# Down projection in waves of six accumulators, with x loaded by chunk and wave and chunk 2's stores held

### What does this kernel compute?

```python
dWd = ((h_lang @ Wdd.T + bdd) * 0.1).reshape(16, 128, 512)
dWu = ((h_lang @ Wdu.T + bdu) * 0.1).reshape(16, 512, 128)
down = relu(einsum('bld,bnd->bln', x, Wd + dWd) + bd)
up = einsum('bln,bdn->bld', down, Wu + dWu) + bu
return x + up
```

### What does the change do?

Six accumulators take the place of four, and the 16 batch elements go through the down projection in waves of six, six and four, each wave chunk by chunk over its accumulators. The first wave's chunks 0 to 2 are run between the `wdd` tiles of chunks 1 to 3, one matmul after each of six tiles. x is loaded by wave and chunk: the first wave between the `wdd` tiles, the second and third behind the last of them, among the `wdu` tiles. The eight `wdu` tiles of the first output chunk are generated two in the second wave, four in the third and two behind it. All four stores of output chunk 2 wait for the last tile, where two did. The loops over tiles are unrolled on all engines. The amount of data, the matmuls and the VectorE and ScalarE operations stay as they are.

```diff
@@ -30,18 +15,19 @@
 CH_TILES = TILES // DCH
 RING = 4
 GEN_BANKS = 2
-MAIN_BANKS = 4
-PAIR = BATCH // CH_TILES
-GROUP = 2 * PAIR
-HELD = 2 * GROUP
+ACC_BANKS = 6
+WAVES = [(0, 6), (6, 12), (12, 16)]
+PAIR = 2
+GROUP = 4
 DELTA_SCALE = 0.1
-assert PAIR * GEN_BANKS == MAIN_BANKS
-def build(nc, wdd, wdu, bases, small, x, out):
+def acc_bank_of_up(u):
+    return (u + BATCH) % ACC_BANKS
+def build(nc, wdd, wdu, bases, small, xw, out):
     f32 = mybir.dt.float32
     ALU = mybir.AluOpType
     ACT = mybir.ActivationFunctionType
@@ -58,7 +44,7 @@
         neck = sbuf("neck", [P, BATCH, DCH * NECK])
         wu = sbuf("wu", [P, 2, BATCH, P])
         ring = sbuf("ring", [P, RING, TILE])
-        turned = sbuf("turned", [P, 2, BANK])
+        turned = sbuf("turned", [P, GEN_BANKS, BANK])
         base = sbuf("base", [P, DIM])
         small_sb = sbuf("small_sb", [P, QUAD + 1 + DCH])
         cond_t = small_sb[:, 0:QUAD]
@@ -68,12 +54,12 @@
         raw = wu[:, 1].rearrange("p b n -> p (b n)").rearrange("p (k n) -> p k n", k=4)
         gen_ps = [ctx.enter_context(nc.psum_tensor(f"gen_ps{n}", [P, BANK], f32)) for n in range(GEN_BANKS)]
-        main_ps = [ctx.enter_context(nc.psum_tensor(f"main_ps{n}", [P, SEQ], f32)) for n in range(MAIN_BANKS)]
+        main_ps = [ctx.enter_context(nc.psum_tensor(f"main_ps{n}", [P, SEQ], f32)) for n in range(ACC_BANKS)]
         bases_loaded = sem("bases_loaded")
         small_loaded = sem("small_loaded")
         tile_loaded = [sem(f"tile_loaded{n}") for n in range(RING)]
-        x_loaded = [sem(f"x_loaded{n}") for n in range(BATCH // PAIR)]
+        x_loaded = [[sem(f"x_loaded{w}_{c}") for c in range(DCH)] for w in range(len(WAVES))]
         base_made = sem("base_made")
         generated = sem("generated")
         gen_turned = sem("gen_turned")
@@ -88,88 +74,97 @@
         @block.sync
         def _(sp):
-            def load_x(k):
-                sp.dma_start(x_sb[:, :, k * PAIR:(k + 1) * PAIR, :].rearrange("p c b l -> p c (b l)"),
-                             x[k]).then_inc(x_loaded[k], 16)
-            for s in range(RING):
-                sp.dma_start(ring[:, s, :], wdd[s]).then_inc(tile_loaded[s], 16)
-            with sp.Fori(1, TILES // RING - 1) as i:
-                for s in range(RING):
-                    sp.wait_ge(generated, (i - 1) * RING + (s + 1))
-                    sp.dma_start(ring[:, s, :], wdd[i * RING + s]).then_inc(tile_loaded[s], 16)
-            load_x(0)
-            for t in range(TILES - RING, TILES):
-                sp.wait_ge(generated, t - RING + 1)
-                sp.dma_start(ring[:, t % RING, :], wdd[t]).then_inc(tile_loaded[t % RING], 16)
-            for k in range(CH_TILES):
-                if k + 1 < BATCH // PAIR:
-                    load_x(k + 1)
-                sp.wait_ge(generated, TILES + k - RING + 1)
-                sp.dma_start(ring[:, k % RING, :], wdu[k]).then_inc(tile_loaded[k % RING], 16)
-            with sp.Fori(CH_TILES // RING, TILES // RING) as i:
-                for s in range(RING):
-                    sp.wait_ge(generated, i * RING + (TILES - RING + s + 1))
-                    sp.dma_start(ring[:, s, :], wdu[i * RING + s]).then_inc(tile_loaded[s], 16)
+            def load_x(w, c):
+                b0, b1 = WAVES[w]
+                sp.dma_start(x_sb[:, c, b0:b1, :], xw[w][c]).then_inc(x_loaded[w][c], 16)
+            def load_tile(g):
+                if g >= RING:
+                    sp.wait_ge(generated, g - RING + 1)
+                src = wdd[g] if g < TILES else wdu[g - TILES]
+                sp.dma_start(ring[:, g % RING, :], src).then_inc(tile_loaded[g % RING], 16)
+            for c in range(DCH):
+                for k in range(CH_TILES):
+                    load_tile(c * CH_TILES + k)
+                    if k == 0 and c > 0:
+                        load_x(0, c - 1)
+            load_x(0, DCH - 1)
+            load_x(1, 0)
+            load_x(1, 1)
+            load_tile(TILES)
+            load_x(1, 2)
+            load_tile(TILES + 1)
+            load_x(1, 3)
+            for c in range(DCH):
+                load_tile(TILES + 2 + c)
+                load_x(2, c)
+            for k in range(2 + DCH, TILES):
+                load_tile(TILES + k)
         @block.tensor
         def _(pe):
-            def generate(g, slot, bank, loads, refill):
-                pe.wait_ge(tile_loaded[slot], loads * 16)
-                if refill:
-                    pe.wait_ge(gen_turned, g + (1 - GEN_BANKS))
+            def generate(g):
+                pe.wait_ge(tile_loaded[g % RING], 16 * (g // RING + 1))
+                if g >= GEN_BANKS:
+                    pe.wait_ge(gen_turned, g - GEN_BANKS + 1)
                 for j in range(NQ):
-                    last = nc.tensor.matmul(gen_ps[bank][QUAD * j:QUAD * j + QUAD, :], cond_t,
-                                            ring[:, slot, j * BANK:(j + 1) * BANK], start=True, stop=True)
+                    last = nc.tensor.matmul(gen_ps[g % GEN_BANKS][QUAD * j:QUAD * j + QUAD, :], cond_t,
+                                            ring[:, g % RING, j * BANK:(j + 1) * BANK], start=True, stop=True)
                 last.then_inc(generated, 1)
+            def down(w, c, b):
+                if b == WAVES[w][0]:
+                    pe.wait_ge(weights_ready, CH_TILES * (c + 1))
+                    pe.wait_ge(x_loaded[w][c], 16)
+                if c == 0 and b >= ACC_BANKS:
+                    pe.wait_ge(relu_done, b - ACC_BANKS + 1)
+                mm = nc.tensor.matmul(main_ps[b % ACC_BANKS][:, :], neck[:, b, c * NECK:(c + 1) * NECK],
+                                      x_sb[:, c, b, :], start=(c == 0), stop=(c == DCH - 1))
+                if c == DCH - 1:
+                    mm.then_inc(down_done, 1)
+            def up(c, b):
+                u = c * BATCH + b
+                if u < ACC_BANKS:
+                    pe.wait_ge(relu_done, BATCH - ACC_BANKS + u + 1)
+                else:
+                    pe.wait_ge(out_ready, u - ACC_BANKS + 1)
+                nc.tensor.matmul(main_ps[acc_bank_of_up(u)][:, :], wu[:, c % 2, b, :], neck[:, b, :],
+                                 start=True, stop=True).then_inc(up_done, 1)
             pe.wait_ge(small_loaded, 16)
-            for g in range(RING):
-                generate(g, g, g % GEN_BANKS, 1, g >= GEN_BANKS)
-            with pe.Fori(1, TILES // RING) as i:
-                for s in range(RING):
-                    generate(i * RING + s, s, s % GEN_BANKS, i + 1, True)
-            pe.wait_ge(weights_ready, TILES)
-            for k in range(CH_TILES):
-                pe.wait_ge(x_loaded[k], 16)
-                for b in range(PAIR * k, PAIR * k + PAIR):
-                    if b >= MAIN_BANKS:
-                        pe.wait_ge(relu_done, b - MAIN_BANKS + 1)
-                    for c in range(DCH):
-                        last = nc.tensor.matmul(main_ps[b % MAIN_BANKS][:, :],
-                                                neck[:, b, c * NECK:(c + 1) * NECK], x_sb[:, c, b, :],
-                                                start=(c == 0), stop=(c == DCH - 1))
-                    last.then_inc(down_done, 1)
-                g = TILES + k
-                generate(g, g % RING, g % GEN_BANKS, g // RING + 1, True)
-            pe.wait_ge(relu_done, BATCH)
-            for c in range(DCH):
-                pe.wait_ge(weights_ready, TILES + (c + 1) * CH_TILES)
+            for c in range(DCH):
+                for k in range(CH_TILES):
+                    generate(c * CH_TILES + k)
+                    if c > 0 and 1 <= k <= ACC_BANKS:
+                        down(0, c - 1, k - 1)
+            for b in range(*WAVES[0]):
+                down(0, DCH - 1, b)
+            for c in range(DCH):
+                for b in range(*WAVES[1]):
+                    down(1, c, b)
+                if c >= 2:
+                    generate(TILES + c - 2)
+            for c in range(DCH):
+                for b in range(*WAVES[2]):
+                    down(2, c, b)
+                generate(TILES + 2 + c)
+            for k in range(2 + DCH, CH_TILES):
+                generate(TILES + k)
+            for c in range(DCH):
                 for k in range(CH_TILES):
                     if c < DCH - 1:
-                        g = TILES + (c + 1) * CH_TILES + k
-                        generate(g, g % RING, g % GEN_BANKS, g // RING + 1, True)
+                        generate(TILES + (c + 1) * CH_TILES + k)
+                    if k == 0:
+                        pe.wait_ge(weights_ready, TILES + (c + 1) * CH_TILES)
                     for b in range(PAIR * k, PAIR * k + PAIR):
-                        u = c * BATCH + b
-                        if u >= MAIN_BANKS:
-                            pe.wait_ge(out_ready, u - MAIN_BANKS + 1)
-                        nc.tensor.matmul(main_ps[u % MAIN_BANKS][:, :], wu[:, c % 2, b, :],
```

(85 more changed lines are left out.)

### What does the profiler show before the change?

The page is one execution under the profiler, slowest core; times in us unless marked ns, Lnnn a source line. Parts: engine busy times, 40 slices in busy tenths (PEclk is TensorE's granted clock), DMA queues, the critical chain, the costliest instruction groups (busy, mean ns, idle before and its releaser), DMA issues.

```text
span 263.4 us, 2523 instructions
## 1 busy us (share of the span) xinstructions
PE 206.4 (78%) x768; PEld 58.1 (22%) x768; DVE 129.0 (49%) x194; ACT 16.1 (6%) x20; POOL 0.2 (0%) x4
## 2 busy tenths in 40 slices
PE   0575666675842879999999997999778878877993
PEld 0000000000000033343333432222222222222441
DVE  0265645454550531012120123999757777667884
ACT  0000000000000004132142221000000000000000
POOL 0000000000000000000000000000000000000000
PEclk9997775766575559999999999999999999999999
DMA  6999999999999999999999843999999999996786
GB/s 257 427 424 419 425 422 422 419 424 423 422 408 427 410 415 412 415 415 410 413 414 417 358 163 124 379 403 394 419 429 424 430 424 427 425 429 272 308 355 253
DMA packets 16757, 101.81 MB, mean 386 GB/s; under 512 B 1648, under 2 KB 1648, under 8 KB 6896
## 3 DMA queue, kind: packets, MB, share of 16 engines
q1 hardware_dynamic: 13440, 83.89, 77.8%
q10 hardware_dynamic: 3312, 17.85, 16.5%
HBM read 84.95 MB, written 16.78 MB: 386 GB/s over the span
## 4 chain that ended last, share of the span: by engine, by line
DMA 48%; PE 47%; issue 2%; DVE 1%; SPq 1%; DVEq 0%
DMA ring<-wdd 27%; PE main_ps L152 22%; DMA ring<-wdu 21%; PE gen_ps L132 14%; PE main_ps L171 11%; DVE turned L185 1%; SPq L97 0%; DVE x_sb L225 0%; DVE neck L191 0%; SPq L102 0%; SPq L121 0%; DVEq L225 0%; DVEq L191 0%
## 5 line engine op out<-in xcount | busy, mean ns | idle before, releaser
L132 PE MATMUL gen_ps<-ring,small_sb 128*32 128x512 f32 x512 | 89.5, 779 | 51.2 <-DMA ring<-wdd 35.6
L185 DVE STREAM_TRANSPOSE turned<-gen_ps 128x512 f32<-128x512 f32 x64 | 45.9, 717 | 107.0 <-PE gen_ps L132 106.1
L171 PE MATMUL main_ps<-neck,wu 128*128 128x512 f32 x128 | 61.3, 612 | 0.0
L152 PE MATMUL main_ps<-x_sb,neck 128*128 128x512 f32 x128 | 59.1, 616 | 1.6 <-DVE neck L191 1.6
L225 DVE SCALAR_TENSOR_TENSOR x_sb<-main_ps,small_sb,x_sb 128x512 f32 x64 | 45.6, 744 | 1.7
L132 PEld LDWEIGHTS gen_ps<-ring,small_sb 128*32 128x32 f32 x512 | 11.3, 120 | 123.7 <-issue 62.7
L152 PEld LDWEIGHTS main_ps<-x_sb,neck 128*128 128x128 f32 x128 | 24.4, 196 | 37.2 <-issue 33.9
L171 PEld LDWEIGHTS main_ps<-neck,wu 128*128 128x128 f32 x128 | 22.3, 189 | 39.3 <-issue 23.7
L191 DVE SCALAR_TENSOR_TENSOR wu<-turned,base 128x256 f32 x32 | 19.2, 599 | 6.4 <-DVE turned L185 6.4
L191 DVE SCALAR_TENSOR_TENSOR neck<-turned,base 128x256 f32 x32 | 19.1, 596 | 4.9 <-DVE turned L185 4.9
L238 ACT ACTIVATE neck<-main_ps,small_sb 128x512 f32 x16 | 11.0, 687 | 32.7 <-PE main_ps L152 32.6
## 6 DMA issues: line engine op xcount, KB each, us to landing
ring<-wdd SPq DMA_DIRECT2D x32, 1024.0 KB, 7.9
ring<-wdu SPq DMA_DIRECT2D x32, 1024.0 KB, 13.4
x_sb<-x SPq DMA_DIRECT2D x8, 2048.0 KB, 22.3
out<-x_sb ACTq DMA_DIRECT2D x12, 1024.0 KB, 9.0
out<-x_sb ACTq DMA_DIRECT2D x7, 512.0 KB, 2.7
wu<-bases ACTq DMA_DIRECT2D x1, 1024.0 KB, 9.8
out<-x_sb ACTq DMA_DIRECT2D x2, 256.0 KB, 2.9
small_sb<-small ACTq DMA_DIRECT2D x1, 18.5 KB, 5.0
```

What stands on the lines that cost most here:

```text
L132: last = nc.tensor.matmul(gen_ps[bank][QUAD * j:QUAD * j + QUAD, :], cond_t, ring[:, slot, j * BANK:(j + 1) * BANK], start=True, stop=True)
L152: last = nc.tensor.matmul(main_ps[b % MAIN_BANKS][:, :], neck[:, b, c * NECK:(c + 1) * NECK], x_sb[:, c, b, :], start=(c == 0), stop=(c == ...
L171: nc.tensor.matmul(main_ps[u % MAIN_BANKS][:, :], wu[:, c % 2, b, :], neck[:, b, :], start=True, stop=True).then_inc(up_done, 1)
L185: nc.vector.transpose(turned[:, bank, :], gen_ps[bank][:, :]).then_inc(gen_turned, 1)
```

### How fast was the old version?

| what | before |
|---|---|
| time, median of three runs | 264.1 us (263.96 to 265.37) |
| span of the profiled execution | 263.4 us |
| TensorE busy, matmuls | 206.4 us (78%) |
| VectorE busy | 129.0 us (49%) |
| ScalarE busy | 16.1 us (6%) |
| moved by DMA | 101.81 MB, mean 386 GB/s |
| mean granted TensorE clock | 0.888 |

### Faster or slower?

New time over old: 0.9677, so faster.

| what | before | after |
|---|---|---|
| median time | 264.74 us (263.96 to 265.53, 4 runs) | 255.69 us (255.60 to 255.72, 4 runs) |
| ratio | | 0.9677, 95% interval 0.9635 to 0.9719 |
| span of the profiled execution | 263.4 us | 253.9 us (its time: 255.69 us) |
| TensorE busy, matmuls | 206.4 us | 200.5 us |
| VectorE busy | 129.0 us | 128.8 us |

The change makes the kernel 9 us faster, by the ratio 3.2%. The same data move, and VectorE does the same work: what changed is how long the DMA engines stand still. In the profile after, L114 is the generation, L124 the down projection, L136 the up projection, L86 a tile load.

The account below looks back on a forecast made before the run. The prediction took the DMA engines to bound the kernel; 9.6 us of regained transfer plus about 5 from held stores less about 2 put the last up-projection run near 231 us, and 231 + 20 gave 251 us, range 247 to 257.

Parts of the forecast that it names:

- the transfer won back behind the down projection: From 145 to 165 us, where TensorE's down projection cut DMA to 216 GB/s: all 9.6 us of lost transfer won back.
- DMA bounds the kernel: Whole kernel: DMA engines move 101.81 MB and set the time, at 414 GB/s where loads are not held back.
- where I had 150: Start of the up projection: claimed near 150 us, not 163.57, after 46 down matmuls (40.5) and eight generations (8).
- bring the last tiles 5 us forward: End of the loads: last tiles land about 5 us earlier because 2 MB of stores now stand behind them.
- output chunk 2 gives back 2: Output chunk 2: little but tiles to load, 1 MB per 2.92 us of TensorE, which loses about 2 us again.
- 9.6 + 5 - 2 = 12.6 us: Last unbroken run of up projections: claimed to begin 12.6 us earlier than 243.52 us.
- 20 us pass from the start of the last unbroken run of up projections to the end: Kernel's end: some 20 us remain as before; 8.4 MB of held stores need 20 us at 414 GB/s, nearly fitting.
- where I had 231: Start of the last unbroken run of up projections: claimed near 231 us, against 243.52 before.
- The way to the other side: First phase and final drain: low-clock interleaved matmuls stall the ring, stores drain at 299 GB/s; 265 us; slower had 0.02.

### Why was the prediction right, and 4.7 us too low?

The forecast was 251 us, 247 to 257; measured were 255.69 us against 264.74, a ratio of 0.9677 (0.9635 to 0.9719). The direction and the mechanism held; one term, the transfer won back behind the down projection, came out at half its size. The main cause of the gain: 18 matmuls of the down projection moved into stretches where TensorE waited for tiles, so that the stretch in which it is too busy to generate, and in which no new tile can therefore be loaded, became shorter. With the first wave put back behind the tiles, and all else as changed, the kernel took 268.08 us, 12.4 us more than with it and more than the kernel before. The rest of the change so costs 3.7 us without the interleaving, in spite of the held stores.

Point by point:

- That DMA bounds the kernel, at full rate wherever loads are not held back: held. The changed kernel moves 423 GB/s from 100 to 140 us and 425 from 218 to 228. The time lost to standstills accounts for the difference: 17.5 us without interleaving against 4.7 with it, where the times differ by 12.4 us.
- That the whole 9.6 us of transfer are won which the kernel before lost from 145 to 165 us, since x and the eight tiles stream without a gap: this is the step that failed in size. From 140 to 155 us the changed kernel still moves only 291 GB/s, which costs 4.7 us against 423, so only 9.8 - 4.7 = 5.1 us were won. I had counted the work and the bytes of the stretch, and not the rhythm at its end: the last part of x has landed by about 141 us, and in the last wave the kernel generates once in 4.63 us, which frees one ring buffer of 1 MB, a transfer of 2.5 us at 423 GB/s. With the same eight generations placed earlier among the waves, the kernel took 252.61 us, 3.1 us less, and what it lost there was 1.9 us. (In a second profile of the changed kernel the loss was 3.3 us, at 330 GB/s; the size differs between executions.) The up projection began at 154.0 us where I had 150, partly because VectorE had to turn and place the last tiles first, until 153.97 us; by then the transfers were at 418 GB/s again.
- That the two more held stores bring the last tiles 5 us forward, of which output chunk 2 gives back 2: held, in both parts. With two stores held in place of four the loads ended 5 us later, the last run of up projections began 3.2 us later, and the kernel took 258.24 us, 2.55 more; alone in the kernel before the hold was worth 3.9 us (261.27 against 265.15). The loads of the changed kernel end some 11.7 us earlier than before, near 229.0 in place of 240.7 us, and the last run only 9.6 us earlier: some 2 us are given back, where TensorE, at 2.91 us a tile (1.00 and 1.91), goes through the last five tiles without a wait. The nearness of this 2 is in part luck: worked out for all eight tiles of the chunk, 2.92 us against the 2.53 that 1.05 MB take at 414 GB/s, it would be 3.1.
- Together: I had 9.6 + 5 - 2 = 12.6 us, and the runs show 5.1 + 5 - 2 = 8.1 us of the 9.6 by which the last run begins earlier. The other 1.5 us I had not foreseen. About 1 us of it can be read from the rate while x is loaded, 423 GB/s from 100 to 140 us where it was 414 from 100 to 145; whether the new layout of x did that, no run shows. This unforeseen gain brought the forecast nearer than its terms were.
- That 20 us pass from the start of the last unbroken run of up projections to the end: held. The run took 15.66 us before and after, and the end came 19.9 and 20.0 us behind its start, which moved from 243.52 to 233.90 us where I had 231.
- The sum was a sum of the span, and I gave it as the time. In the profiled execution after, the span is 253.9 us and the time 255.69, and in the experiments too the time lies 1.7 to 2.0 us above the span of the same execution. Of the 4.7 us by which the forecast was low, 1.8 are this, and 2.9 the later start of the last run. That start varies from execution to execution: in a second profile of the same program, of an execution of 253.77 us, it is at 231.94, and there TensorE's clock had stayed at full speed where it fell in the first (last section).
- The way to the other side, 265 us with interleaved matmuls at a low clock that stall the ring, and held stores that drain at 299 GB/s, did not come about. The clock was low (a mean of 0.74 from 30 to 60 us and 0.75 from 60 to 90), but nothing stalled: over the slices from 32 to 89 us, where matmuls are interleaved, the page of the changed kernel shows 413 to 431 GB/s, and the held stores drained at 411 GB/s.

The unrolled loops did not help: put alone in the kernel before, they gave a ratio of 1.0053 (1.0022 to 1.0084). What the six accumulators do in the up projection was not separated from the rest.

The held stores have a cost of their own. Between the last tile and the first store the DMA engines moved 127 GB/s for 4 us, a standstill of 2.8 us; the kernel before, with two stores held, had one of 2.4 us (147 and 197 GB/s from 240 to 244 us). As long as TensorE's last run sets the end, it costs nothing: in the kernel with the generations placed earlier, letting the stores go one tile sooner left the time at 252.86 us beside 252.61. With six stores held there, the drain sets the end, and the sooner release brought 253.13 us down to 251.36, where the intervals overlap a little. The Trainium skill, "DMA: Bandwidth & Descriptors", section "Anatomy of one DMA — SWDGE (gpsimd) path", puts a fixed cost of some 2 us on a transfer, most of it the wait until the last byte is confirmed, before its semaphore rises. That section is about transfers issued by another engine than the two of this kernel, and here the trace leaves less room for such a wait: the last bytes move between 230.0 and 230.5 us and the first held store is issued at 231.13, 0.6 to 1.1 us later, while half of the 2.8 us is the slackening of the rate before.

### What carries over to other kernels?

Where transfers are the limit, look for the stretches in which they stand still, and ask which engine must do what before the next buffer comes free; move work out of those stretches, and place what frees a buffer as early in them as its data allow. Count the rhythm of the last stage too: work that fits in sum may still free buffers too seldom. A store can wait behind the last loads if TensorE has enough to do meanwhile, but if the drain of the stores sets the end, let it go one load before the last, or the queue runs empty between the two.

### What did the runs show that I had not expected?

A short wait of TensorE can cost more than itself. In the changed kernel it waits 2.6 us for a part of x, and the granted clock behind that wait is low, by the table by stages (the clock is the last column but two):

```profile
99.00:102.00 3.00, 0.35 (x2) 0.30 (x2) 1.99 (x3) 0.00 (x0) 0.00 (x0) 1.00 1.01 430
102.00:106.00 4.00, 4.00 (x7) 1.54 (x6) 0.00 (x0) 2.55 (x3) 0.00 (x0) 0.57 1.01 430
```

A mean of 0.57 over 4 us means that most of it ran at the lower of the two levels, 1.2 GHz, right after a stretch with the granted clock at 1.00. The 24 down matmuls from 101.65 us took 22.53 us. In the second profile of the same program TensorE waits 2.7 us at the same place, but the clock stays at 1.00 from 102 to 106 us, and the same 24 matmuls take 1.7 us less:

```profile
101.59 20.84 PE main_ps L124 x48
```

The transfers then move 330 GB/s from 140 to 155 us in place of 291, the last run of up projections begins at 231.94 us in place of 233.90, and that execution took 253.77 us, the other 255.69. So the same program, with much the same wait, can come out 1.9 us apart. That the clock makes this difference is read from one execution of each kind; why it fell in one and not in the other, no run shows. Several effects in this document are no larger, so such a difference is to be read from the medians of several executions and not from two single profiles.
